# Attention values and denominators in one product, with the division between two 32x32 turns on VectorE

## The chip, the cores and the metric

The kernel runs on one core of one Trainium2 chip. The metric is the device time of one execution in microseconds (us). The engines are TensorE (PE in the profile, PEld for its weight loads), VectorE (DVE), ScalarE (ACT), GpSimd (POOL) and SyncE (SP), which here only issues transfers.

## The reference

One gated cross-attention layer and one mixture-of-experts layer, on 32 sequences of 64 tokens with 128 features, all in fp32:

```python
x = x + tanh(g_xattn) * attention(layernorm(x), ctx)   # 16 heads of 8 features
x = x + tanh(g_ffn) * ffn(layernorm(x))                 # 8 experts of 64, the best 2 by a router, and one shared of 128
# attention:
attn = softmax(einsum('bqhd,bkhd->bhqk', q, k) * 8 ** -0.5)
out = einsum('bhqk,bkhd->bqhd', attn, v).reshape(B, T_q, 128) @ w_o.T
```

## The kernel before

The 2048 tokens are 16 tiles of 128 tokens, two sequences each. A tile goes through two parts. The attention part: `projections` (queries, keys, values), `scores` (into the four banks of `ps_s`), on DVE `maximum` of each row and two `shift`s by it, on ScalarE two `exponentials` of eight heads each, on TensorE two `probs_transposed` of four 128x128 transposes each, on ScalarE two `copy_probs` into `pT`, then `weighted_values`, the division on DVE, `output_projection`, and `first_residual`. The feed-forward part: `second_stats`, `second_mean`, an inverse root on POOL, `second_norm` on ScalarE, `second_norm_transposed`, a split of the result into two fp32r parts (`copy_second_norm`, `second_norm_rest`), then `gate` and `up` in two halves of the features (three passes each), `tanh`, `gated`, `gated_up`, the router's picks on POOL, `weigh` on POOL, `products_transposed`, `copy_products`, `down` and `second_residual`, and a store by SP.

Every engine has its own order of work, written out by hand: a start (tiles 0 to 3), a loop `for s in range(4, 13)` of nine equal steps, and a tail. One step of the loop takes tile s through scores to the copied probabilities, tile s - 1 through values and output, tile s - 3 through gate and up, and tile s - 4 through weigh and down. Engines meet at semaphores only; a step waits where its input, or the place for its output, isn't ready. The banks are single: `scores(s + 1)` needs `pT_copied[1]` of tile s, and `output_projection` needs `oT_ready`. `keep_warm` issues products of zeros in places where TensorE would idle.

The probabilities in `pT` lie as [two heads x 64 keys, pair of heads, 128 queries] and are not divided. Before the change `weighted_values` (lines 667 to 686) makes two results in `ps_o`, both with features on the partitions and queries in the columns: the denominators `D` by 8 products of 128 columns with a matrix of ones from the constants, repeated over the 8 features of each head, and the values `O` by 16 products of 64 columns with `v_window`, which takes 32 of the 48 columns of `vx` so that two pairs of heads accumulate into one block of 32 partitions. `inverse_denominators` (line 483) takes the reciprocal of all 128 x 128 denominators, and `attention_output` (line 487) multiplies. Each fp32 matmul shows as two records.

## Time and profile before

| | us |
|---|---|
| median of 3 runs (145.22 to 146.18) | 145.24 |
| the profiled execution | 145.17 |
| its span in the profile | 143.4 |

| engine | busy, us | share of the span |
|---|---|---|
| PE | 130.9 | 91% |
| PEld | 112.7 | 79% |
| DVE | 116.5 | 81% |
| ACT | 94.8 | 66% |
| POOL | 92.3 | 64% |

The granted clock of TensorE is at its full level in all 40 slices of the span. The difference between the execution's time and its span is 1.8 us outside the instructions of the profile. A busy PE is one with a matmul in its pipeline; durations of matmuls overlap, so the chain of waits gives what each adds. Passes on one of the other engines can overlap by a little as well.

### The profile page before, as it was taken

What the parts mean: (1) busy time and instruction counts of PE and PEld (TensorE: products, weight loads), DVE (VectorE), ACT (ScalarE), POOL (GpSimd) and SP (SyncE); (2) the same over time, 40 slices, a digit from 0 to 9 for tenths busy, and PEclk for the clock granted to TensorE, in tenths of its full rate; (3) what the DMA queues carried; (4) which work ended last, traced back from release to release, by engine and by line L of the source; (5) the groups of instructions that cost most, each with busy time, mean ns of one, the idle gap of its engine ahead of it and who ended that gap; (6) DMA issues with size and microseconds to landing.
All of it is one profiled execution on the core that took longest, in us unless ns stands there. A gap on an engine that the chain in (4) does not pass through costs nothing.

```text
span 143.4 us, 4869 instructions
## 1 busy us (share of the span) xinstructions
PE 130.9 (91%) x1778; PEld 112.7 (79%) x1778; DVE 116.5 (81%) x331; ACT 94.8 (66%) x278; POOL 92.3 (64%) x214
## 2 busy tenths in 40 slices
PE   7968887999999999999999999999997998887963
PEld 7946664869897989898988989797986788776952
DVE  4296999999898979798989898988989597675660
ACT  2555976969677776869594949497945955644420
POOL 1061956579786959585858585858659786778220
PEclk9999999999999999999999999999999999999999
DMA  4991010001010102020101010100001000000010
GB/s 117 312 397 51 0 41 2 27 17 37 22 40 17 42 0 59 0 59 5 55 5 55 5 55 0 51 11 23 0 0 27 0 18 5 18 5 18 0 37 18
DMA packets 5638, 5.92 MB, mean 41 GB/s; under 512 B 624, under 2 KB 4848, under 8 KB 5616
## 3 DMA queue, kind: packets, MB, share of 16 engines
q1 hardware_dynamic: 5040, 4.70, 10.5%
q10 hardware_dynamic: 576, 0.92, 2.0%
q8 instruction: 14, 0.23, 0.7%
q14 instruction: 8, 0.07, 0.2%
HBM read 4.57 MB, written 1.05 MB: 39 GB/s over the span
## 4 chain that ended last, share of the span: by engine, by line
PE 56%; ACT 14%; DVE 12%; POOL 7%; issue 5%; DMA 4%; POOLq 0%; ACTq 0%; DVEq 0%
PE ps_o L745 9%; PE ps_s L663 5%; PE ps_o L676 4%; PE ps_s L652 4%; DMA ctx<-ctx_x 4%; ACT probs L307 4%; PE ps_s L734 4%; PE ps_g L705 4%; PE ps_u L705 3%; PE ps_o L683 3%; DVE row_max L471 3%; ACT pT L313 3%; PE ps_u L622 3%; DVE probs L478 2%; PE ps_g L706 2%
## 5 line engine op out<-in xcount | busy, mean ns | idle before, releaser
L307 ACT ACTIVATE probs<-probs,rstd 128x512 f32<-128x512 f32 x32 | 22.7, 718 | 9.1 <-DVE probs L478 9.0
L219 POOL TENSOR_TENSOR hw<-hu,rw 128x256 f32<-128x256 f32 (+1 forms) x31 | 22.2, 733 | 5.8 <-DVE rw L560 4.3
L471 DVE TENSOR_REDUCE row_max<-ps_s 128x16 f32<-128x1024 f32 x16 | 19.5, 1221 | 2.8 <-PE ps_s L652 1.9
L745 PE MATMUL ps_o<-we,hT 128*128 128x128 f32 x160 | 20.6, 276 | 0.3 <-ACT hT L338 0.3
L478 DVE TENSOR_TENSOR probs<-ps_s,row_max 128x512 f32<-128x512 f32 x32 | 20.8, 682 | 0.1
L526 DVE SCALAR_TENSOR_TENSOR sg<-th,ps_g 128x384 f32<-128x384 f32 (+1 forms) x32 | 15.4, 482 | 6.1 <-ACT th L328 6.0
L745 PEld LDWEIGHTS ps_o<-we,hT 128*128 128x128 f32 x160 | 19.2, 191 | 0.7 <-issue 0.6
L328 ACT ACTIVATE th<-ps_g 128x384 f32<-128x384 f32 (+1 forms) x32 | 14.2, 443 | 7.2 <-PE ps_g L707 7.0
L230 POOL TENSOR_TENSOR km<-kT,ca 128x512 f32<-128x512 f32 x15 | 15.6, 1042 | 4.6 <-ACT kT L284 4.6
L533 DVE TENSOR_TENSOR hu<-sg,ps_u 128x384 f32<-128x384 f32 (+1 forms) x32 | 15.5, 484 | 1.0
L485 DVE RECIPROCAL rden<-ps_o 128x128 f32<-128x128 f32 x16 | 15.1, 945 | 0.7 <-PE ps_o L683 0.7
L313 ACT COPY pT<-ps_s 128x512 f32<-128x512 f32 x28 | 15.6, 610 | 0.1
L663 PE MATMUL ps_s<-cb,probs 128*128 128x128 f32 x112 | 15.2, 275 | 0.4 <-ACT probs L307 0.3
L338 ACT COPY hT<-ps_s 128x384 f32<-128x384 f32 (+1 forms) x32 | 12.5, 435 | 3.6 <-PE ps_s L734 2.8
L297 ACT COPY vx<-ps_qkv 64x64 f32<-64x64 f32 x64 | 13.2, 207 | 0.6
L663 PEld LDWEIGHTS ps_s<-cb,probs 128*128 128x128 f32 x112 | 12.5, 141 | 1.0 <-ACT probs L307 0.8
L734 PE MATMUL ps_s<-cb,hw 128*128 128x128 f32 x80 | 12.5, 274 | 0.9 <-DVE hw L219 0.8
L705 PE MATMUL ps_g<-we_lo,x2h 128*128 128x384 f32 (+1 forms) x32 | 12.7, 396 | 0.5 <-DVE sg L526 0.5
L425 POOL TENSOR_SCALAR pick<-cb,top_atf,top_p 128x8 f32<-128x8 f32 x30 | 11.8, 402 | 1.6
L705 PE MATMUL ps_u<-we_lo,x2h 128*128 128x392 f32 (+1 forms) x32 | 11.7, 366 | 0.4 <-DVE x2l L508 0.4
L414 POOL TENSOR_TENSOR den<-e,pows 128x1 f32<-128x1 f32 x15 | 2.9, 192 | 14.1 <-ACT e L332 14.1
L652 PE MATMUL ps_s<-km,qT 32*64 32x256 f32 x256 | 11.0, 399 | 0.3 <-ACT pT L313 0.2
(91 smaller groups left out, 317.5 us busy)
## 6 DMA issues: line engine op xcount, KB each, us to landing
ctx<-ctx_x SPq DMA_DIRECT2D x14, 128.0 KB, 2.4
out<-x_all SPq DMA_DIRECT2D x16, 64.0 KB, 1.5
we<-w_ffn SPq DMA_DIRECT2D x1, 576.0 KB, 8.4
we<-w_ffn SPq DMA_DIRECT2D x1, 388.0 KB, 7.4
x_all<-x SPq DMA_DIRECT2D x1, 384.0 KB, 5.9
x_all<-x ACTq DMA_DIRECT2D x1, 384.0 KB, 7.8
ca<-consts_a SPq DMA_DIRECT2D x1, 258.0 KB, 3.4
ctx<-ctx_x ACTq DMA_DIRECT2D x2, 128.0 KB, 4.8
```

The costliest lines, as they stand in the source:

```text
L219: eng.tensor_tensor(hw[:, part[f]].rearrange("p (e f) -> p e f", f=FE), hu[:, part[f]].rearrange("p (e f) -> p e f", f=FE), rw[:, e0:e1].r ...
L230: eng.tensor_tensor(km[:, t % 2, :, :, :], keys, mask, ALU.mult).then_inc(km_ready, 1)
L307: act.activation(half, half, ACT.Exp, scale=rstd1[:, t:t + 1]).then_inc(probs_ready[c], 1)
L313: act.copy(pT[:, 4 * c:4 * c + 4, :], pT_bank(t, c).rearrange("p (c t) -> p c t", t=P)).then_inc(pT_copied[c], 1)
L471: dve.tensor_reduce(row_max[:].rearrange("p (q h) -> p q h", h=4), ps_s[:, :, 0:4 * SEQ].rearrange("p q (h k) -> p q h k", k=SEQ), AX.X, A ...
L478: dve.tensor_tensor(probs[:, t % 2, heads, :].rearrange("p (q h) k -> p q h k", h=4), ps_s[:, 2 * c:2 * c + 2, 0:4 * SEQ].rearrange("p q ( ...
L533: dve.tensor_tensor(hu[:, part[f]], sg[:, part[f]], ps_u[:, 0:width[f]], ALU.mult) \
L652: mm = pe.matmul(ps_s[cols, quad, 0:4 * SEQ].rearrange("p (h k) -> p h k", k=SEQ), qT[rows, t % 2, cols], km[rows, t % 2, b, :, :], start= ...
L663: mm = pe.transpose(pT_bank(t, c)[:, P * i:P * (i + 1)], probs[:, t % 2, h:h + 2, :].rearrange("p h k -> p (h k)"), ident)
L705: pe.matmul(out_cols, x2h[:], we_lo[:, cols], start=True, stop=False)
L734: mm = pe.transpose(hT_bank(f)[:, P * i:P * (i + 1)], hw[:, P * c:P * (c + 1)], ident)
L745: mm = pe.matmul(Y2, hT[:, c, :], we[:, E_D + P * c:E_D + P * (c + 1)], start=(c == 0), stop=(c == CHUNKS - 1))
```

## The change

`D`, its products and its matrix of ones go. `vx` has 32 columns for each pair of heads: 16 of values, two of ones (one for the rows of each head, set once at the start by two fills), 14 of zeros. One product of a pair then gives 16 rows of values, two rows of denominators and 14 of zeros in a block of 32 partitions, without accumulation over pairs, and `PV` lays the results out so that each 32 x 32 block holds one pair and 32 queries. On DVE, `values_turned` transposes each 32 x 32 block of the 256 columns from PSUM into `pv`, where queries now lie on the partitions; `inverse_denominators` takes the reciprocal of 16 columns (two for each of 8 pairs of heads and half sequences); `divided_values` multiplies 128 columns by them; `attention_output` transposes the 32 x 32 blocks again into `oT`. TensorE's `down` waits for the first turn instead of `oT_ready`. In the loop the four DVE passes take the place of the two, with `router_logits` between the reciprocal and the division, `gated(s - 3, 0)` between the division and the second turn, and `gated_up(s - 3, 0)` ahead of `router_max`. The other engines' loops keep their order. The orders of start and tail are written anew on all four engines. The constants are 32 KB smaller.

The diff, with the start and tail orders cut to the lines that the prediction speaks of:

```diff
-B_ID, B_IOTA, B_ONES, B_GATES, B_BIAS, B_O, B_END = 0, 128, 136, 200, 202, 210, 338
+B_ID, B_IOTA, B_GATES, B_BIAS, B_O, B_END = 0, 128, 136, 138, 146, 274
...
-        vx = sbuf("vx", [P, 2, SEQS * QUADS, 2, 48])
+        vx = sbuf("vx", [P, 2, SEQS * QUADS, 2, 32])
         row_max = sbuf("row_max", [P, HEADS])
         probs = sbuf("probs", [P, 2, HEADS, SEQ])
         pT = sbuf("pT", [P, PAIRS, P])
-        rden = sbuf("rden", [P, P])
+        pv = sbuf("pv", [P, PAIRS, 32])
+        rden = sbuf("rden", [P, PAIRS, 2])
+        attn = sbuf("attn", [P, PAIRS, 2, HD])
         oT = sbuf("oT", [P, P])
         st2 = sbuf("st2", [P, 6])
...
-        O, Y2, Y1, D = (ps_o[:, P * i:P * (i + 1)] for i in range(4))
+
+
+        PV = ps_o[:, 0:2 * P].rearrange("p (b k c i) -> p b c k i", b=SEQS, k=2, c=2)
+        Y2, Y1 = ps_o[:, 2 * P:3 * P], ps_o[:, 3 * P:4 * P]
...
+        pv_ready, pv_turned = sem("pv_ready"), sem("pv_turned")
+        rden_done, attn_done = sem("rden_done"), sem("attn_done")
...
-        def v_window(slot, b, pair):
-            c = pair % 2
-            return vx[:, slot, QUADS * b + pair // 2, :, :].rearrange("p c w -> p (c w)")[:, 32 * c:32 * c + 32]
...
-            act.wait_ge(vx_zeroed, 1)
+            act.wait_ge(vx_set, 1)
...
-            copy_values(2); copy_probs(1, 0); copy_probs(1, 1); copy_keys(3); exponentials(2, 0); exponentials(2, 1)
-            copy_probs(2, 0); copy_queries(3); second_norm(0); copy_probs(2, 1); copy_second_norm(0); copy_values(3)
-            tanh(0, 0); exponentials(3, 0); exponentials(3, 1); copy_keys(4); copy_queries(4); copy_probs(3, 0)
-            tanh(0, 1); second_norm(1); copy_probs(3, 1); top_ratio(0); copy_values(4)
+            copy_values(1); exponentials(0, 0); exponentials(0, 1); copy_keys(2); copy_probs(0, 0); copy_queries(2)
+            round_weights(0); copy_probs(0, 1); round_weights(1); exponentials(1, 0); exponentials(1, 1)
+            copy_values(2); copy_probs(1, 0); copy_probs(1, 1); copy_keys(3); copy_queries(3); exponentials(2, 0)
+            exponentials(2, 1); copy_values(3); copy_probs(2, 0); second_norm(0); copy_probs(2, 1); copy_keys(4)
...
-            first_inverse_roots(0); masked_keys(pool, 1); masked_keys(pool, 2); split_weights(0); split_weights(1)
-            masked_keys(pool, 3); second_inverse_root(0); first_inverse_roots(1); second_inverse_root(1)
-            masked_keys(pool, 4); top_share(0)
+            first_inverse_roots(0); masked_keys(pool, 1); masked_keys(pool, 2); split_weights(1); split_weights(0)
+            masked_keys(pool, 3); second_inverse_root(0); masked_keys(pool, 4); first_inverse_roots(1)
+            second_inverse_root(1); top_share(0)
...
             dve.memset(vx[:], 0.0).then_inc(vx_zeroed, 1)
+            dve.wait_ge(vx_zeroed, 1)
+            for h2 in range(2):
+                ones = dve.memset(vx[SEQ * h2:SEQ * (h2 + 1), :, :, :, 2 * HD + h2:2 * HD + h2 + 1], 1.0)
+            ones.then_inc(vx_set, 1)
...
+            def values_turned(t):
+                dve.wait_ge(pv_ready, t + 1)
+                dve.transpose(pv[:].rearrange("p j r -> p (j r)"), ps_o[:, 0:2 * P]).then_inc(pv_turned, 1)
+
             def inverse_denominators(t):
-                dve.wait_ge(pv_ready, t + 1)
-                dve.reciprocal(rden[:], D).then_inc(rden_done, 1)
+                dve.wait_ge(pv_turned, t + 1)
+                dve.reciprocal(rden[:], pv[:, :, 2 * HD:2 * HD + 2]).then_inc(rden_done, 1)
+
+            def divided_values(t):
+                dve.wait_ge(rden_done, t + 1)
+                dve.tensor_tensor(attn[:], pv[:, :, 0:2 * HD].rearrange("p j (h d) -> p j h d", d=HD),
+                                  rden[:].rearrange("p j (h o) -> p j h o", o=1).broadcast_to([P, PAIRS, 2, HD]),
+                                  ALU.mult).then_inc(attn_done, 1)
 
             def attention_output(t):
-                dve.wait_ge(rden_done, t + 1)
-                dve.tensor_tensor(oT[:], O, rden[:], ALU.mult).then_inc(oT_ready, 1)
+                if t >= 1:
+                    dve.wait_ge(y1_ready, t)
+                dve.wait_ge(attn_done, t + 1)
+                dve.transpose(oT[:], attn[:].rearrange("p j h d -> p (j h d)")).then_inc(oT_ready, 1)
...
+                values_turned(s - 1)
                 inverse_denominators(s - 1)
+                router_logits(s - 3)
+                divided_values(s - 1)
+                gated(s - 3, 0)
                 attention_output(s - 1)
-                router_logits(s - 3)
-                gated(s - 3, 0)
+                gated_up(s - 3, 0)
                 router_max(s - 3)
-                gated_up(s - 3, 0)
...
+            gated(10, 0); gated_up(10, 0); first_residual(12); second_stats(12); gated(10, 1); gated_up(10, 1)
+            second_mean(12); router_index(10); second_residual(9); second_norm_rest(11); maximum(14); gated(11, 0)
+            shift(14, 0); shift(14, 1); values_turned(13); router_logits(11); inverse_denominators(13)
+            gated_up(11, 0); divided_values(13); router_max(11); attention_output(13); gated(11, 1)
+            first_residual(13); gated_up(11, 1); second_stats(13); router_index(11); second_mean(13)
...
+            gated_up(13, 0); divided_values(15); router_index(13); gated(13, 1); attention_output(15)
+            gated_up(13, 1); second_norm_rest(14); first_residual(15); second_stats(15); second_mean(15)
...
-                for c in range(2):
-                    for quad in range(QUADS):
-                        pe.matmul(D[32 * quad:32 * quad + 32, :], cb[:, B_ONES + 32 * c:B_ONES + 32 * (c + 1)],
-                                  pT[:, 2 * quad + c, :], start=(c == 0), stop=(c == 1), tile_position=(0, 32 * quad))
                 for b in range(SEQS):
                     cols = slice(SEQ * b, SEQ * (b + 1))
                     for c in range(2):
                         for quad in range(QUADS):
-                            pair = 2 * quad + c
-                            mm = pe.matmul(O[32 * quad:32 * quad + 32, cols], v_window(t % 2, b, pair), pT[:, pair, cols],
-                                           start=(c == 0), stop=(c == 1), tile_position=(0, 32 * quad))
+                            mm = pe.matmul(PV[32 * quad:32 * quad + 32, b, c, :, :], vx[:, t % 2, QUADS * b + quad, c, :],
+                                           pT[:, 2 * quad + c, cols].rearrange("p (k i) -> p k i", k=2),
+                                           start=True, stop=True, tile_position=(0, 32 * quad))
...
-                pe.wait_ge(oT_ready, issued["values"])
+                pe.wait_ge(pv_turned, issued["values"])
...
-            keep_warm(4, ps_o); projections(2); probs_transposed(0, 0); scores(1); probs_transposed(0, 1)
+            projections(2); keep_warm(4, ps_o); probs_transposed(0, 0); scores(1); probs_transposed(0, 1)
...
-            second_norm_transposed(0); scores(3); up(0, 0); output_projection(1); gate(0, 0); weighted_values(2)
-            projections(4); probs_transposed(3, 0); gate(0, 1); probs_transposed(3, 1); output_projection(2)
-            up(0, 1)
+            projections(4); second_norm_transposed(0); output_projection(1); scores(3); weighted_values(2); up(0, 0)
+            gate(0, 0); probs_transposed(3, 0); gate(0, 1); probs_transposed(3, 1); output_projection(2); up(0, 1)
...
-            second_norm_transposed(10); scores(13); projections(14); gate(10, 0); up(10, 0); weighted_values(12)
...
-            down(10); up(12, 1); second_norm_transposed(13); weighted_values(14); gate(13, 0); up(13, 0)
-            products_transposed(11, 0); probs_transposed(15, 0); products_transposed(11, 1); output_projection(14)
-            probs_transposed(15, 1); gate(13, 1); down(11); up(13, 1); products_transposed(12, 0)
-            second_norm_transposed(14); weighted_values(15); gate(14, 0); up(14, 0); products_transposed(12, 1)
-            output_projection(15); products_transposed(13, 0); gate(14, 1); products_transposed(13, 1); down(12)
-            up(14, 1); second_norm_transposed(15); pe.wait_ge(pT_copied[1], n_tiles); keep_warm(2, s_banks[1])
...
+            scores(13); second_norm_transposed(10); weighted_values(12); projections(14); gate(10, 0); up(10, 0)
...
+            second_norm_transposed(13); down(11); gate(13, 0); weighted_values(15); up(13, 0)
+            products_transposed(12, 0); gate(13, 1); products_transposed(12, 1); up(13, 1)
+            second_norm_transposed(14); output_projection(15); gate(14, 0); up(14, 0); products_transposed(13, 0)
+            gate(14, 1); up(14, 1); second_norm_transposed(15); pe.wait_ge(pT_copied[1], n_tiles)
+            keep_warm(2, s_banks[1]); down(12); up(15, 0); products_transposed(13, 1); gate(15, 0); down(13)
+            products_transposed(14, 0); gate(15, 1); products_transposed(14, 1); up(15, 1); down(14)
+            products_transposed(15, 0); products_transposed(15, 1); down(15)
...
-    for c in range(2):
-        for d in range(HD):
-            consts_b[r, B_ONES + 32 * c + 16 * c + HD * (r // SEQ) + d] = 1
```

## Rows read from the trace of the kernel before

**Rows 1.** The windows view: a middle step, and the tail up to 131.2 us; busy us by engine
```profile
67.41:74.95 7.54, 7.54 (x109) 6.58 (x109) 6.74 (x20) 5.56 (x17) 5.53 (x13) 1.00 0.10 29
97.60:131.20 33.60, 30.29 (x416) 26.15 (x416) 27.87 (x80) 21.06 (x60) 25.35 (x65) 1.00 0.04 10
```

**Rows 2.** The chain of waits in a middle step: start us, length us, what
```profile
69.03 0.57 PE ps_o L676 x16
...
72.74 0.22 PE ps_o L692 x2
...
73.32 0.36 PE ps_u L705
...
73.67 0.12 PE ps_u L706
...
73.91 1.11 PE ps_o L745 x10
```

**Rows 3.** Timelines of that step: start us, length us, engine, line, instruction
```profile
68.20 1.23 DVE L471 TENSOR_REDUCE row_max<-ps_s 128x16 f32<-128x1024 f32 x1
...
69.54 1.28 DVE L478 TENSOR_TENSOR probs<-ps_s,row_max 128x512 f32<-128x512 f32 x2
...
70.32 0.73 ACT L307 ACTIVATE probs<-probs,rstd 128x512 f32<-128x512 f32 x1 [0.93 <-DVE probs L478]
...
70.74 0.95 DVE L485 RECIPROCAL rden<-ps_o 128x128 f32<-128x128 f32 x1
...
70.95 0.47 ACT L328 ACTIVATE th<-ps_g 128x384 f32<-128x384 f32 x1
...
71.32 0.71 ACT L307 ACTIVATE probs<-probs,rstd 128x512 f32<-128x512 f32 x1
...
71.72 0.29 DVE L489 TENSOR_TENSOR oT<-ps_o,rden 128x128 f32<-128x128 f32 x1
...
71.93 0.16 DVE L513 TENSOR_TENSOR logits<-ps_u,cb 128x8 f32<-128x8 f32 x1
...
72.00 0.55 DVE L526 SCALAR_TENSOR_TENSOR sg<-th,ps_g 128x384 f32<-128x384 f32 x1
...
72.58 0.39 PE L692 MATMUL ps_o<-cb,oT 128*128 128x128 f32 x2
...
72.68 0.56 DVE L533 TENSOR_TENSOR hu<-sg,ps_u 128x384 f32<-128x384 f32 x1
...
73.86 0.41 ACT L328 ACTIVATE th<-ps_g 128x256 f32<-128x256 f32 x1
...
75.28 0.34 DVE L564 SCALAR_TENSOR_TENSOR x_all<-ps_o,g_half,x_all 128x128 f32<-128x128 f32 x1
...
72.08 0.20 PEld L663 LDWEIGHTS ps_s<-cb,probs 128*128 128x128 f32 x2
```

**Rows 4.** Groups by line and shape, all of the execution: busy us, mean ns
```profile
L533 DVE TENSOR_TENSOR hu<-sg,ps_u 128x256 f32<-128x256 f32 x16 | 6.7, 417 | 0.5
...
L544 DVE RECIPROCAL top_p<-den 128x1 f32<-128x1 f32 x1 | 0.2, 156 | 0.0
```

**Rows 5.** Timeline of the start
```profile
8.53 1.06 PE L622 MATMUL ps_o<-zeros 128*128 128x128 f32 x8
...
11.41 0.49 PE L632 MATMUL ps_qkv<-ca,ctx 128*128 128x128 f32 x2 [1.83 <-DMA ctx<-ctx_x]
...
23.09 0.86 ACT L297 COPY vx<-ps_qkv 64x64 f32<-64x64 f32 x4
...
29.63 0.69 PE L652 MATMUL ps_s<-km,qT 32*64 32x256 f32 x16 [0.19 <-ACT pT L313]
```

**Rows 6.** Timeline of the tail
```profile
124.50 0.30 PE L701 MATMUL ps_g<-cb,x2ln 128*128 128x128 f32 x1 [0.44 <-ACT x2ln L318]
...
127.28 0.28 DVE L489 TENSOR_TENSOR oT<-ps_o,rden 128x128 f32<-128x128 f32 x1
...
127.70 0.46 PE L692 MATMUL ps_o<-cb,oT 128*128 128x128 f32 x2 [0.40 <-DVE oT L489]
```

More of the change, by code:

```diff
@@ L606, in _ @@
[L606 to L609 removed]
+            second_residual(8); maximum(13); second_norm_rest(10); shift(13, 0); values_turned(12); shift(13, 1)
@@ L775, in _ @@
                 down(s - 4)
-            second_norm_transposed(10); scores(13); projections(14); gate(10, 0); up(10, 0); weighted_values(12)
-            products_transposed(9, 0); gate(10, 1); probs_transposed(13, 0); probs_transposed(13, 1)
-            products_transposed(9, 1); output_projection(12); up(10, 1); second_norm_transposed(11); projections(15)
-            scores(14); gate(11, 0); down(9); up(11, 0); gate(11, 1); weighted_values(13); up(11, 1)
-            second_norm_transposed(12); products_transposed(10, 0); probs_transposed(14, 0); probs_transposed(14, 1)
@@ new lines, in _ @@
+            probs_transposed(13, 0); products_transposed(9, 0); products_transposed(9, 1); output_projection(12)
+            probs_transposed(13, 1); gate(10, 1); up(10, 1); down(9); second_norm_transposed(11); scores(14)
+            gate(11, 0); up(11, 0); weighted_values(13); gate(11, 1); projections(15); products_transposed(10, 0)
+            probs_transposed(14, 0); products_transposed(10, 1); up(11, 1); output_projection(13)
+            probs_transposed(14, 1); second_norm_transposed(12); down(10); scores(15); up(12, 0); gate(12, 0)
```

79 lines of the change are left out of this document (36 added, 43 removed).

## Prediction

> **What bounds the kernel now.** I read the busy time by stage first (is an engine full?), then the chain of waits of one step of the middle, the timeline of the same step (who arrives last at each handover), and last the timelines of the start and the end. The middle is nine equal steps (tiles 4 to 12, scores(4) at 29.63 us [rows 5] to about 97.5) of 7.54 us each. In one TensorE is busy all the time, DVE for 6.74 us, ScalarE for 5.56 [rows 1]; the chain of waits there is TensorE from end to end [rows 2]. That looks like a step bounded by TensorE's work, in which 0.57 us of removed products would come off whole. The timeline says otherwise [rows 3]: the second exponential of the step ends at 72.03, and the weight load of the fifth transpose of the probabilities, the first that needs it, starts at 72.08. TensorE is full, but it arrives at this place just as ScalarE does. Ahead of it a second chain runs from the same scores: row maximum from 68.20, the two shifts from 69.54, exponential, tanh, exponential to 72.03. It holds no product that the change takes away.
>
> In the tail TensorE is idle for a tenth of the time until 131.2 [rows 1]; there single waits set the order, such as the one before tile 14's transpose [rows 6].
>
> **The change part by part, in a middle step.** Times are those of the step in [rows 3].
>
> TensorE. The 8 denominator products (16 records) go, 0.57 us of the chain [rows 2]. The value products keep their number and size, so no change. One wait after the exponentials shrinks too: the first pass of the 256-column "up" takes 0.36 us of the chain and the next 0.12 [rows 2], because it waits for `hu`, which starts at 72.68 [rows 3]. That is 0.24 us.
>
> DVE. Out: a reciprocal of 128 columns, 0.95 us, and a multiplication, 0.29 [rows 3]. In: a turn of 256 columns out of PSUM, a reciprocal of 16, a multiplication of 128, a turn of 128. Reciprocal: one column takes 0.156 us and 128 take 0.945, so 6.2 ns a column and 0.25 us for 16 [rows 3, 4]. Multiplication: as now, 0.29. No row shows a turn. It does no arithmetic, so the nearest rows are the passes of 256 and 128 columns, 0.42 and 0.29 us [rows 3, 4]; the lower end is the fixed part of 0.156 each, the upper the only slower rate that a row has, the reciprocal's 6.2 ns a column: 1.7 and 0.95 us. I take 0.42 and 0.29. The lower end would save the 0.08 us of waiting below, 0.7 in the middle; the upper is a rival. Sum in 1.25, out 1.24: DVE's work is even.
>
> The Trainium skill, "VectorE: DVE Perf Modes", section on the three transpose paths, gives 311 ns for 128×128 in bf16 and says nothing of fp32. By it both turns would be some 0.02 us dearer, `oT` 0.05 us later, and the whole 0.5 us longer, 144.0 us as an estimate; no row here shows it.
>
> DVE in order. A pass starts 0.08 us before the one ahead of it ends if it needs nothing of it (shifts to 70.82, reciprocal at 70.74), and 0.03 after if it does (reciprocal to 71.69, `oT` at 71.72) [rows 3]. So: turn 70.74 to 71.16; reciprocal 71.19 to 71.44; router logits, now in between, to 71.52; division 71.48 to 71.77; gate (0.55 us; its tanh ends at 71.4) 71.69 to 72.24; second turn 72.16 to 72.45. Now `oT` is done at 72.01. TensorE's output product starts at 72.58, right behind the transposes [rows 3]. A product that did wait for `oT`, in the tail, started 0.14 us after its end (127.56 to 127.70) [rows 6], so this one would at 72.60. It has no cover left: 0.02 late, and I add 0.06 for starting from a standstill. `hu` then runs from 72.37, 0.3 us earlier than now, which is what removes the 0.24 us wait. The router maximum moves behind `hu` (to 73.0); the ratio on ScalarE asks for it only near 73.7, after the probability copies. `first_residual` waits for the later product and ends near 73.5, still ahead of the gate pass that waits for a tanh from 73.86 [rows 3].
>
> Sum of a step: the 0.57 us falls ahead of the exponential and turns into waiting there. What is left is 7.54 − 0.24 + 0.08 = 7.38. A second loop has nothing to do with TensorE: row maximum 68.20, exponentials, ScalarE's full queue up to the tanh of 73.86, two passes, the residual from 75.28 to 75.63, next maximum at 75.55 at the earliest [rows 3]: 7.35. Both agree, so nine steps give 9 × 0.16 = **1.4 us**.
>
> **Start.** Four warming products (8 records, 1.06 us with the run-out of the last, 0.9 without) stood in the idle time before the third context tile landed; they now stand behind its projections, which wait for that transfer until 11.41 [rows 5]. So transpose and scores of tiles 0 and 1 come 0.9 us later, and so do their maximum and shifts. The shorter way from `pT` to `oT` (0.57 less on TensorE, 0.1 more in waits between four dependent passes instead of two) gives 0.45 back at tile 0. Then `copy_values(3)`, 0.86 us [rows 5], moves ahead of `copy_probs(2, 0)` on ScalarE, and scores(3) waits for those copies. POOL's weight splits now wait for both roundings, some 1.7 us later; the keys of tile 3 queued behind them are not wanted before 23 us, nor the weights before tile 0's norm. The smaller constants (32 KB less) and the smaller clear of `vx` (1024 instead of 1536 columns plus two short fills) lie under the first transfers: nothing. Carried through by hand, scores(4) comes 0.6 us later (0 to 1.2): **+0.6**.
>
> **Tail.** Tile 15's value products now stand behind tile 14's norm transpose, which waits 0.44 us for ScalarE, until 124.50 [rows 6]; in the new order they come before it, so tile 15 gets ahead. Four tiles also lose 0.57 us each on TensorE, where it is 10% idle [rows 1], so half of 2.3 at most counts. Against it: `down(12)`, 1.11 us [rows 2], moves behind tile 15's norm transpose and before its "up", where about 0.7 isn't hidden by the norm's own copies, and products_transposed(13, 1) adds 0.2. By hand tile 15's residual comes 1.8 us earlier, and 0.9 is left at the end: **−0.9** (−2.3 to +0.5).
>
> Sum: +0.6 − 1.4 − 0.9 = −1.7. The profiled execution took 145.17 us, the median of the runs is 145.24: **143.5 us**.
>
> **Rivals.**
> *TensorE's work is the bound after all.* Then a step loses 0.57 + 0.24 us, nine times 7.3, and with the ends 137.6. For: TensorE is busy throughout [rows 1, 2]. Against: the load follows the exponential by 0.05 us, and a handover inside DVE alone takes 0.03 [rows 3], so there is no slack left; `oT` and the second loop would each have to be misread too. Chance 0.03.
> *The ends give what TensorE loses there.* Start 0, tail −2.3, middle −1.4: 141.5. For: tile 15's way is freed of a wait and four tiles of a product [rows 6]. Against: the warming products' new place [rows 5]. Chance 0.17.
> *The turns are dear (slower).* A turn at two passes per column takes 0.69 and 0.42 us; `oT` comes 0.4 us later, and the output product waits for it in every tile, with everything behind it (the two last passes of the up and gate halves, the down product, the next scores). The step is 7.78, +2.1 for the middle, and with the ends (+0.3 for their seven tiles' waits beyond the sum above) 147.3. It decides from 0.16 us a tile (middle even) and costs 1% from about 0.35. For: nothing covers `oT`, and fp32 may not run at one column a cycle. Against: every pass of rows 3 but the reciprocal does. At the reciprocal's rate it would be above 165; I give that 0.01 and leave it out. Chance together 0.13.
> *The new orders of the ends give nothing or cost.* Start +1.2, tail +0.5, middle −1.4: 145.5. The warming products behind the transfer are a plain loss; the tail can't be read with certainty. Chance 0.25.
> My forecast, 142.5 to 144.4: 0.42.
>
> That the change doesn't remove the products it names isn't open: the diff deletes the loop.
>
> **How the numbers follow.** A measurement of this kernel tells about 1% (1.45 us) from no change, so 143.8 is the line. Below it lie the two rivals that gain more (0.20), 0.31 of the forecast's 0.42 and 0.02 of the rival with costly ends: faster 0.53. Slower by 1% (above 146.7): 0.11 of the dear turns' 0.13 and 0.02 of the costly ends: 0.13. Same: the rest, 0.34. The range of 8 in 10 leaves out TensorE's case and the far half of the one at 141.5 below, and most of the dear turns above: 141.2 to 146.2.
>
> **What would show it.** In the profile after: a step of 7.38 us; TensorE idle about 0.5 us before the probability transposes, put down to ScalarE's exponential; the first 256-column "up" without its wait; turns of 0.42 and 0.29 us; the output product waiting for `oT`; scores(4) after 30 us; tile 15's output product, at 127.70 now, more than 1 us earlier. A turn above 0.6 us, or a step under 7.2, makes me wrong, the first towards slower.

## The result, and the profile after

The changed kernel takes 146.45 us (median of 17 runs) where the kernel before takes 145.33 (17 runs beside it): ratio 1.0086 with an interval of 1.0054 to 1.0118. It is slower by nearly 1%; 143.5 was forecast. Its profiled execution took 146.21 us, with a span of 144.4; before, 145.17 and 143.4. So the two profiles differ by 1.0 us in the same direction, and they can be compared place by place. Medians count every execution; a ratio leaves out those more than 1.5% above the fastest of the same kernel. Ten of the 17 executions after have TensorE's granted clock at 1.00 or 0.997 over the span and took 146.1 to 146.6 us; of the seven at 0.985 to 0.988, one took 146.1 and six took 147.6 to 148.4, and that second level appears in some experiments too. The 10 at full clock have a median of 146.3.

The steps show the work of each part. The row maximum of a tile (L471 before, L477 after) marks the same point of every step, and the last residual marks the end:

| starts, us | before | after | after - before |
|---|---|---|---|
| maximum of tile 1 | 13.51 | 14.11 | +0.60 |
| maximum of tile 2 | 17.52 | 19.53 | +2.01 |
| maximum of tile 4 | 30.41 | 32.52 | +2.11 |
| maximum of tile 12 | 90.84 | 92.07 | +1.23 |
| last residual | 141.06 | 142.12 | +1.06 |

The start costs 2.1 us (forecast +0.6), the eight steps between tiles 4 and 12 give back 0.88 (a step is 7.54 and 7.45 us long from the second of them on), and the tail gives 0.17 (forecast −0.9).

Timeline of the changed kernel's start, VectorE and GpSimd (start us, length us, engine, line, instruction, and in brackets the idle time before it with what ended it; a row with x2 is two instructions):

```profile
16.05 3.06 POOL L393 TENSOR_TENSOR we_lo<-we,we_hi 128x512 fp32r<-128x512 f32 x2 [2.44 <-ACT we_hi L281]
...
17.05 0.25 DVE L495 RECIPROCAL rden<-pv 128x16 f32<-128x16 f32 x1
17.34 1.92 DVE L499 TENSOR_TENSOR attn<-pv,rden 128x128 f32<-128x128 f32 x1
19.29 0.31 DVE L507 STREAM_TRANSPOSE oT<-attn 128x128 f32<-128x128 f32 x1
19.53 1.19 DVE L477 TENSOR_REDUCE row_max<-ps_s 128x16 f32<-128x1024 f32 x1
```

The division of tile 0 takes 1.92 us, and everything behind it on VectorE is 1.6 us late, the maximum of tile 2 first. It ends at 19.26, 0.15 after the second of GpSimd's two weight splits, which runs from 17.29 to 19.11. The reciprocal of the same kernel runs beside the same splits in its usual 0.25 us. The timeline of the kernel before holds the counterpart: there the splits ran from 14.70 to 17.78, and the multiplication that started at 17.31 among them took 0.29 us.

```profile
14.70 3.08 POOL L391 TENSOR_TENSOR we_lo<-we,we_hi 128x776 fp32r<-128x776 f32 x2
...
17.31 0.29 DVE L489 TENSOR_TENSOR oT<-ps_o,rden 128x128 f32<-128x128 f32 x1
```

What differs is where the operands lie: the old multiplication read one from PSUM (`ps_o`), the new one reads both from SBUF (`pv`, `rden`), as the splits do.

TensorE at the start of the changed kernel, which answers to [rows 5]:

```profile
11.12 0.49 PE L655 MATMUL ps_qkv<-ca,ctx 128*128 128x128 f32 x2 [1.67 <-DMA ctx<-ctx_x]
...
11.89 1.06 PE L645 MATMUL ps_o<-zeros 128*128 128x128 f32 x8
12.79 0.60 PE L686 MATMUL ps_g<-cb,probs 128*128 128x128 f32 x4
```

The warming products (L645) now stand between the transfer and the transposes, 0.9 us that the transfer used to hide, as forecast. The maximum of tile 1 is only 0.6 later, because in this profile the transfer let TensorE go on at 11.12, 0.29 earlier than before (11.41 [rows 5]): that part is luck.

A middle step. The chain of waits of the changed kernel (start us, length us, what), which answers to [rows 2]:

```profile
69.70 1.23 DVE row_max L477
70.93 0.21 DVE x2l L526
...
71.18 0.44 PE ps_g L724
...
73.14 1.09 PE ps_s L686 x8
74.23 0.36 PE ps_o L711 x2
...
74.94 0.12 PE ps_u L724
```

And its timeline, which answers to [rows 3]:

```profile
72.24 0.44 DVE L491 STREAM_TRANSPOSE pv<-ps_o 128x256 f32<-128x256 f32 x1
...
72.81 0.71 ACT L309 ACTIVATE probs<-probs,rstd 128x512 f32<-128x512 f32 x1
...
73.00 0.30 DVE L499 TENSOR_TENSOR attn<-pv,rden 128x128 f32<-128x128 f32 x1
...
73.57 0.42 PEld L686 LDWEIGHTS ps_s<-cb,probs 128*128 128x128 f32 x4 [0.23 <-ACT probs L309]
73.68 0.30 DVE L507 STREAM_TRANSPOSE oT<-attn 128x128 f32<-128x128 f32 x1
...
74.13 0.46 PE L711 MATMUL ps_o<-cb,oT 128*128 128x128 f32 x2
```

The chain is no longer TensorE's alone: the row maximum and `x2l` behind it are on it. The weight load of the fifth transpose waits 0.23 us for the second exponential, which ends at 73.52; it loads at 73.57. The pass of "up" on 256 columns (L724 at 74.94) costs 0.12, its wait is gone. The output product (L711) costs 0.36 where it cost 0.22: it starts 0.15 after the second turn ends at 73.98. The turns take 0.44 and 0.30 us, the division 0.30. Yet TensorE counts as busy for 7.38 of the 7.45 us (windows view, columns as in [rows 1]):

```profile
68.19:75.64 7.45, 7.38 (x95) 6.05 (x94) 6.66 (x20) 5.56 (x19) 5.63 (x14) 1.00 0.09 28
```

The tail. Timeline of the changed kernel from tile 15's mean to its "up":

```profile
128.23 0.18 DVE L522 BATCH_NORM_AGGREGATE mv<-st 128x2 f32<-128x6 f32 x1
...
128.47 0.83 POOL L221 TENSOR_TENSOR hw<-hu,rw 128x384 f32<-128x384 f32 x1
...
129.25 0.19 POOL L407 TENSOR_TENSOR ve<-mv,pows 128x1 f32<-128x1 f32 x1
...
132.24 1.28 PE L764 MATMUL ps_o<-we,hT 128*128 128x128 f32 x10
...
133.27 0.43 PE L724 MATMUL ps_u<-we_lo,x2h 128*128 128x392 f32 x1
```

Counted from each kernel's maximum of tile 12, tile 15's output product (at 126.91, before at 127.70 [rows 6]) comes 2.0 us earlier than before (36.86 to 34.84), its `x2l` 0.8 earlier (41.03 to 40.27), and the last residual 0.2 earlier (50.22 to 50.05). The head start is real and is given back in two places: between residual and `x2l`, where GpSimd begins the inverse root at 129.25 although the mean is there at 128.41, and behind `x2l`, where `down(12)` stands ahead of "up".

### The profile page after: what moved, and what is told of

Its sections match the earlier page's. It is cut to its first block, busy times and chain, and to the rows that moved or that the text cites. A ratio compares the mean times of both kernels' runs of the same rounds, so it can differ in the third digit from the quotient of the medians.

```text
span 144.4 us, 4406 instructions
## 1 busy us (share of the span) xinstructions
PE 128.9 (89%) x1522; PEld 106.0 (73%) x1522; DVE 117.1 (81%) x365; ACT 94.1 (65%) x278; POOL 93.3 (65%) x214
## 3 DMA queue, kind: packets, MB, share of 16 engines
HBM read 4.54 MB, written 1.05 MB: 39 GB/s over the span
## 4 chain that ended last, share of the span: by engine, by line
PE 46%; DVE 26%; ACT 12%; issue 7%; POOL 4%; DMA 3%; ACTq 0%; DVEq 0%; POOLq 0%
DVE row_max L477 10%; PE ps_o L764 10%; PE ps_s L686 7%; PE ps_s L753 5%; DVE probs L484 4%; PE ps_s L675 4%; PE ps_g L724 4%; DMA ctx<-ctx_x 3%; ACT probs L309 3%; PE ps_u L645 3%; PE ps_o L711 2%; ACT hT L340 2%; ACT th L330 2%; PE ps_g L726 2%; PE ps_g L725 2%
## 5 line engine op out<-in xcount | busy, mean ns | idle before, releaser
L477 DVE TENSOR_REDUCE row_max<-ps_s 128x16 f32<-128x1024 f32 x16 | 19.5, 1216 | 1.5 <-PE ps_s L675 1.0
L686 PE MATMUL ps_s<-cb,probs 128*128 128x128 f32 x112 | 17.1, 279 | 2.3 <-ACT probs L309 2.2
L753 PE MATMUL ps_s<-cb,hw 128*128 128x128 f32 x80 | 13.0, 281 | 2.7 <-DVE probs L484 1.2
L724 PE MATMUL ps_g<-we_lo,x2h 128*128 128x384 f32 (+1 forms) x32 | 12.7, 398 | 1.0 <-DVE x2l L526 0.3
L753 PEld LDWEIGHTS ps_s<-cb,hw 128*128 128x128 f32 x80 | 8.8, 140 | 5.5 <-DVE probs L484 2.9
L701 PE MATMUL ps_o<-pT,vx 128*32 128x64 f32 x512 | 10.5, 222 | 0.8 <-ACT pT L315 0.3
L724 PE MATMUL ps_u<-we_lo,x2h 128*128 128x392 f32 (+1 forms) x32 | 11.0, 343 | 0.2
```

What stands on the lines that cost most here:

```text
L477: dve.tensor_reduce(row_max[:].rearrange("p (q h) -> p q h", h=4), ps_s[:, :, 0:4 * SEQ].rearrange("p q (h k) -> p q h k", k=SEQ), AX.X, A ...
L686: mm = pe.transpose(pT_bank(t, c)[:, P * i:P * (i + 1)], probs[:, t % 2, h:h + 2, :].rearrange("p h k -> p (h k)"), ident)
L724: pe.matmul(out_cols, x2h[:], we_lo[:, cols], start=True, stop=False)
L753: mm = pe.transpose(hT_bank(f)[:, P * i:P * (i + 1)], hw[:, P * c:P * (c + 1)], ident)
```

## The experiments

The theory after the result: (1) the slow division is a contest with GpSimd's splits over SBUF operands; (2) the warming products cost the rest of the start; (3) in the middle the removed TensorE work was no bound, as forecast, and the output product's wait takes back part of the gain; (4) the new tail orders are worth something. Each has a rival below.

**a1_split_waits**: the second split waits for the first division.

```diff
                 pool.wait_ge(we_hi_ready, i + 1)
+                if i == 0:
+                    pool.wait_ge(attn_done, 1)
```

> The changed kernel, but POOL's second weight split (776 columns) also waits for the first division on DVE. Theory (the first division, which now reads both operands from SBUF, stands still while POOL's split runs): the division of tile 0 takes 0.3 us instead of 1.92, the maximum of tile 2 comes 1.6 us earlier, and the execution is 1.0 to 1.6 us shorter than the changed kernel's 146.2. Rival (the first division is slow for another reason, such as being the first of its form): it still takes about 1.9 us and the time is unchanged within 0.2.

Measured: 145.13 us (4 runs: two at 144.35 with the full clock, two at 145.9 and 146.0 with a mean of 0.988), ratio 0.998 (0.9921 to 1.0039). Its profiled execution has a span of 142.6, 1.8 under the changed kernel's, both at full clock; 1.5 of it is there by the maximum of tile 2, the rest in the tail, where tile 12's division takes 0.29 instead of 0.59. GpSimd and VectorE at tile 0's division:

```profile
16.16 1.28 POOL L395 TENSOR_TENSOR we_lo<-we,we_hi 128x512 fp32r<-128x512 f32 x1 [2.16 <-ACT we_hi L281]
...
17.45 0.29 DVE L501 TENSOR_TENSOR attn<-pv,rden 128x128 f32<-128x128 f32 x1
...
17.89 1.82 POOL L395 TENSOR_TENSOR we_lo<-we,we_hi 128x776 fp32r<-128x776 f32 x1 [0.45 <-DVE attn L501]
```

The division lies in the gap between the two splits and takes 0.29 us. The maximum of tile 4 starts at 31.00, which is 0.59 later than before: with the standing division gone, the start costs what was forecast for it (+0.6), or 0.7 if the 0.15 us is added by which the transfer released TensorE earlier than before (11.26 against 11.41).

**a2_rden_psum**: the reciprocals lie in 16 columns of PSUM, nothing is reordered; `down`, whose columns these share a bank with, waits for the second turn.

```diff
-        rden = sbuf("rden", [P, PAIRS, 2])
+        rden = ps_o[:, 0:2 * PAIRS].rearrange("p (j h) -> p j h", h=2)
...
-                pe.wait_ge(pv_turned, issued["values"])
+                pe.wait_ge(oT_ready, issued["values"])
```

> The changed kernel, with the 16 reciprocals written to PSUM (in the turned values' own columns) instead of SBUF, so that the division has one operand in each; the down product waits for the second turn again. Theory (two SBUF operands are what POOL holds up): tile 0's division takes 0.3 us although POOL's split runs as before, tile 12's 0.3 instead of 0.59, and 1.0 to 1.6 us go. Rival (any pass of DVE on SBUF is held up): 1.9 us as before, time unchanged. The step of the middle stays at 7.46 within 0.05 in both.

Measured: 146.09 us (4 runs, 144.49 to 147.63), ratio 1.0009 (0.9947 to 1.007); the one at full clock is that of 144.49, 1.8 under the changed kernel's 146.3 at full clock. The timelines:

```profile
17.81 3.07 POOL L393 TENSOR_TENSOR we_lo<-we,we_hi 128x512 fp32r<-128x512 f32 x2 [3.76 <-ACT we_hi L281]
...
19.30 0.29 DVE L499 TENSOR_TENSOR attn<-pv,ps_o 128x128 f32<-128x128 f32 x1
```

Here the division does run beside a split, from 19.30 inside the splits' 17.81 to 20.88, and takes 0.29. In the pass itself only the place of one operand differs from the changed kernel, so it is neither the splits' presence nor the size of the pass: it is that both inputs lie in SBUF. Tile 12's division shows the same a second time. In the changed kernel it takes 0.59 beside GpSimd's weighing, and again ends 0.14 after it:

```profile
101.93 1.41 POOL L221 TENSOR_TENSOR hw<-hu,rw 128x384 f32<-128x384 f32 x2
...
102.89 0.59 DVE L499 TENSOR_TENSOR attn<-pv,rden 128x128 f32<-128x128 f32 x1
```

In a2 it takes 0.29, at 103.20, inside a weighing from 102.21 to 103.62. With a1 this settles cause (1). The Trainium skill, "SBUF — State Buffer", section "Who interferes with whom", states it as a rule: a VectorE instruction with two SBUF inputs contends with a GpSimd instruction that reads SBUF, and the order of issue decides which of the two stands still. The rows agree with it, 1.92 us with two inputs and 0.29 with one. They show GpSimd losing too: its small pass beside the divisions of tiles 4 to 11 (`shift<-mv,rstd`, one column) takes 0.45 to 0.47 in the changed kernel, and 0.34 in a2 and in the kernel before.

The time itself did not come down as expected, because the profiled execution (and others of this kernel) shows a second thing at the start, TensorE's clock:

```profile
11.48 0.49 PE L655 MATMUL ps_qkv<-ca,ctx 128*128 128x128 f32 x2 [2.38 <-DMA ctx<-ctx_x]
...
12.38 1.91 PE L645 MATMUL ps_o<-zeros 128*128 128x128 f32 x8
```

and in the windows view (columns as in [rows 1]):

```profile
12.00:14.00 2.00, 2.00 (x12) 2.00 (x11) 0.70 (x7) 0.27 (x1) 0.98 (x1) 0.53 0.14 39
```

After 2.38 us without a product the granted clock is 0.53 of full speed on average from 12 to 14 us, close to the lower level of 1.2 GHz instead of 2.4; the products of zeros take 1.91 us instead of 1.06 and the maximum of tile 1 starts at 16.07 instead of 14.11. Of these 1.96 us the transfer, which landed 0.36 later than in the changed kernel's profile, explains 0.36; 1.6 are left for the clock. The changed kernel's own second level lies 1.6 us up as well (146.3 to about 147.9), so it is probably the same thing, but none of its executions at that level was profiled.

**a6_warm_first**: the changed kernel with the warming products back ahead of tile 2's projections.

```diff
-            projections(2); keep_warm(4, ps_o); probs_transposed(0, 0)
+            keep_warm(4, ps_o); projections(2); probs_transposed(0, 0)
```

> The changed kernel with the four warming products back ahead of tile 2's projections. Theory (they stood in the idle time before the context transfer; behind it they delay tiles 0 and 1 by about 0.6 us, and with the wait left bare TensorE's clock falls to half in some executions, for some 2 us more): no execution above 147, the median 0.3 to 0.9 us under the changed kernel's 146.45; tile 0's division still 1.9 us or, with its start moved, a bit less. Rival (the delay is absorbed by tile 0's division standing still): median unchanged within 0.2, but the slow executions gone.

Measured: 145.46 us (12 runs, 145.2 to 146.5), ratio 1.0003 (0.9977 to 1.003). In its profile the maximum of tile 1 starts at 13.29 and the division still takes 1.92 us. The zeros run from 8.89 to 9.95, and the projections behind them have 1.24 us to wait, not 1.67:

```profile
11.19 0.49 PE L655 MATMUL ps_qkv<-ca,ctx 128*128 128x128 f32 x2 [1.24 <-DMA ctx<-ctx_x]
```

Their place is worth 0.9 us against the changed kernel's executions at full clock, and all 12 executions have a clock of 0.997 or 1.00. Cause (2) holds. The place of the zeros bears on the clock as well: with them behind the projections 19 of 33 executions (the changed kernel, a1 to a4) have a mean clock below 0.99, with them ahead 4 of 50 (a6 to a10), and of these only the one in a9 took longer (147.2 us); the three in a8 lost nothing. So the place makes the fall much rarer and doesn't exclude it. The length of the wait alone doesn't decide: a7, with the same order, waited 1.69 us there and kept its clock.

**a7_psum_and_warm**: both repairs together.

> The changed kernel with both: reciprocals in PSUM and the warming products ahead of the projections. Theory (the two losses of the start are separate): 143.9 to 144.6, scores of tile 4 at 29.0 to 30.0 us instead of 31.66. Rival (one hides the other): no better than 145.

Measured: **143.79 us** (6 runs, 143.39 to 144.81) beside 145.28, ratio 0.9899 (0.9862 to 0.9936). This version beats both kernels. The maximum of tile 4 starts at 30.37 (before: 30.41), that of tile 12 at 89.90, the last residual at 139.69: start 0.0, middle −0.9, tail −0.4.

**a8_old_start_psum**: a2 with the start of the kernel before on all four engines.

```diff
-            copy_values(2); copy_probs(1, 0); copy_probs(1, 1); copy_keys(3); copy_queries(3); exponentials(2, 0)
-            exponentials(2, 1); copy_values(3); copy_probs(2, 0); second_norm(0); copy_probs(2, 1); copy_keys(4)
+            copy_values(2); copy_probs(1, 0); copy_probs(1, 1); copy_keys(3); exponentials(2, 0); exponentials(2, 1)
+            copy_probs(2, 0); copy_queries(3); second_norm(0); copy_probs(2, 1); copy_second_norm(0); copy_values(3)
```

(and the orders of GpSimd, VectorE and TensorE in the same way.)

> The reciprocals lie in PSUM as in a2_rden_psum, and the start is issued on all four engines in the order of the kernel before (the two turns and the division put in where the reciprocal and the product were); loop and tail are those of the changed kernel. Theory: of the start's loss only the standing division and the place of the warming products were real, the rest of the new order is worth nothing: row maximum of tile 4 within 0.3 us of 30.37 (its start with both repaired), execution within 0.3 us of 143.8. Rival 1: the new order was needed for the longer passes of the vector engine: maximum of tile 4 at 31 us or later, execution 144.4 us or more. Rival 2: the new order itself costs (the copy of tile 3's values ahead of tile 2's probabilities): maximum of tile 4 before 30.0 us, execution under 143.5 us.

Measured: 144.28 us (10 runs, 144.02 to 145.24) beside 145.35, ratio 0.9905 (0.9878 to 0.9932); maximum of tile 4 at 30.62. The maximum is within the 0.3 us of the theory, the time 0.5 above a7's, just outside. From the maximum of tile 1 to that of tile 4 a8 takes 17.20 us, a7 16.76 and the kernel before 16.90. So there is no further loss in the new order of the start, but a gain of 0.4 us, which the theory had put at nothing; that a8's maximum of tile 4 is only 0.25 later than a7's is owed to a transfer that landed 0.26 earlier.

**b1_before_no_products**: the kernel before without its denominator products for tiles 3 to 11 (the denominators of those tiles are left over from tile 2).

```diff
-                for c in range(2):
+                for c in range(2 if t < 3 or t > 11 else 0):
```

> The kernel before with the denominator products of tiles 3 to 11 left out (their reciprocals read what tile 2 left). Theory (TensorE meets the second exponential with no slack, so removed work ahead of it turns into waiting): the step of 7.54 falls by 0.1 at most, total within 0.9 us of 145.3. Rival (TensorE's work is the bound, as its busy share says): the step falls by 0.57 us to 6.97, total about 140.2.

Measured: 145.03 us (10 runs) beside 145.28, ratio 0.9986 (0.9965 to 1.0007). Two row maxima of its middle and the transposes between:

```profile
68.30 1.23 DVE L471 TENSOR_REDUCE row_max<-ps_s 128x16 f32<-128x1024 f32 x1
...
71.41 0.71 ACT L307 ACTIVATE probs<-probs,rstd 128x512 f32<-128x512 f32 x1
...
72.17 0.42 PEld L663 LDWEIGHTS ps_s<-cb,probs 128*128 128x128 f32 x4 [0.24 <-ACT probs L307]
...
75.84 1.23 DVE L471 TENSOR_REDUCE row_max<-ps_s 128x16 f32<-128x1024 f32 x1
```

The step is 7.54 us, as it was with the products. The 0.57 us that the chain gave them bought nothing; TensorE waits instead, 0.24 us of it for the second exponential, which ends at 72.12.

**a4_products_back**: the changed kernel with 8 products of 128 columns a tile put back on TensorE, their result unused.

```diff
                 pe.wait_ge(pT_copied[1], t + 1)
+                for c in range(2):
+                    for quad in range(QUADS):
+                        pe.matmul(Y1[32 * quad:32 * quad + 32, :], cb[:, B_ID + 32 * c:B_ID + 32 * (c + 1)],
+                                  pT[:, 2 * quad + c, :], start=True, stop=True, tile_position=(0, 32 * quad))
```

> The changed kernel with 8 products of 128 columns for each tile put back (they give nothing that is used). Theory (TensorE has about 0.4 us of waiting for the second exponential in each middle step): the step grows from 7.46 by 0.1 to 0.2 us, total +1 to +3 us. Rival (TensorE's work is the bound): the step grows by 0.57 us, total +7.

Measured: 149.65 us (4 runs, 147.64 to 150.34), ratio 1.0205 (1.0135 to 1.0274). From the second step of the middle on, none of that is there:

```profile
65.95 1.23 DVE L477 TENSOR_REDUCE row_max<-ps_s 128x16 f32<-128x1024 f32 x1
...
69.33 0.93 PEld L686 LDWEIGHTS ps_s<-cb,probs 128*128 128x128 f32 x8
...
73.40 1.22 DVE L477 TENSOR_REDUCE row_max<-ps_s 128x16 f32<-128x1024 f32 x1
```

The step is 7.45 us with the products as without; the eight loads of the transposes run through without a wait. The theory had 0.1 to 0.2 us a step, the rival 0.57. The extra time is elsewhere. The maximum of tile 1 starts at 17.35, 3.24 later than in the changed kernel: TensorE got its third context tile at 12.76 instead of 11.12, and the clock was at 0.85, 0.50 and 0.80 from 12 to 18 us (two-microsecond windows). From the maximum of tile 2 to the end the products do cost 1.05 us: 0.2 up to tile 4, 0.44 up to tile 12, all of it in the first two steps (7.81 and 7.48 instead of 7.37 and 7.44), and 0.41 in the tail (50.46 instead of 50.05). That fits the one execution at full clock, 147.64, which is 1.3 above the changed kernel's.

**b2_before_double**: the kernel before with those products issued twice for tiles 3 to 11.

```diff
+                for c in range(2 if 3 <= t <= 11 else 0):
+                    for quad in range(QUADS):
+                        pe.matmul(D[32 * quad:32 * quad + 32, :], cb[:, B_ONES + 32 * c:B_ONES + 32 * (c + 1)],
+                                  pT[:, 2 * quad + c, :], start=(c == 0), stop=(c == 1), tile_position=(0, 32 * quad))
```

> The kernel before with its 8 products of denominators issued twice for tiles 3 to 11 (same result, 0.57 us more on TensorE at the same place). Theory: in the kernel before TensorE reached the transposes of the probabilities just as the second exponential ended, with no time to spare, so removing work there gave nothing, but adding 0.57 us makes the step longer by about that: 7.54 to 8.0 or 8.1 us, row maximum of tile 12 about 4 us later, execution 149 to 150 us. Rival: the chain over the vector and scalar engines sets the step alone and TensorE has room elsewhere in the step: step 7.54 to 7.65 us, execution 145.3 to 146.3 us.

Measured: 147.5 us (4 runs) beside 145.35, ratio 1.0126 (1.009 to 1.0162). The step is 7.74 or 7.75 us, between theory and rival. Its chain of waits:

```profile
70.11 0.57 PE ps_o L676 x16
70.69 0.44 PE ps_o L680 x16
...
73.38 0.87 PE ps_s L663 x8
...
74.83 0.12 PE ps_u L709
```

The second set adds 0.44 to the chain, not 0.57; and "up" (L709 at 74.83) costs 0.12 where it cost 0.36 [rows 2], since its wait for `hu` takes up 0.24 of the delay. 0.44 − 0.24 = 0.20, the measured difference. So more work on TensorE does lengthen the step and less doesn't shorten it: the kernel before stood just where TensorE's work and the way over the exponentials meet. So (3) is shown from both sides. The theory's figure was a miss: it had the whole 0.57 in the step and 149 to 150 us.

**a9_output_in_gap**: a7 with, in the loop, the second turn ahead of the gate's pass, and the output product between the two halves of the transposes.

```diff
                 divided_values(s - 1)
-                gated(s - 3, 0)
                 attention_output(s - 1)
+                gated(s - 3, 0)
...
                 probs_transposed(s, 0)
-                probs_transposed(s, 1)
                 output_projection(s - 1)
+                probs_transposed(s, 1)
```

> The kernel with both (reciprocals in PSUM, warming first), and in the middle the second turn ahead of the gate pass on DVE and the output product between the two groups of probability transposes on TensorE. Theory (the step is one loop: scores, maximum, shifts, exponentials, second group of transposes, output product, gate and up halves, down, scores; an output product of 0.36 us leaves it for TensorE's wait in front of the second exponential): the step falls from 7.46 to 7.3 to 7.4, where ScalarE's and DVE's own loop of about 7.33 holds it; total 0.5 to 1.4 us under the kernel with both. Rival (the gate pass, now 0.3 us later, holds up the gate and up halves): step 7.46 or more.

Measured: 145.37 us (12 runs), ratio 1.0027 (0.9997 to 1.0057); step 7.65 us. The rival had the number right, but another wait shows up than the one it named: the output product waits for the second turn, and the second half of the transposes stands behind it until 72.94.

```profile
72.64 0.46 PE L711 MATMUL ps_o<-cb,oT 128*128 128x128 f32 x2 [0.28 <-DVE oT L507]
...
72.94 0.60 PE L686 MATMUL ps_s<-cb,probs 128*128 128x128 f32 x4
```

**a10_turn_before_gate**: a7 with the first of these two edits alone.

> The kernel with reciprocals in PSUM and warming products ahead (143.8 us), and in the loop the second turn issued before the gate's product of the first half, not after it. Theory: the output product's wait for the second turn (about 0.14 us of a step) was on the path and goes, the gate's product is 0.3 us later and has that to spare: step 7.45 to 7.31 us, execution 142.7 us. Rival 1: what the second turn gains the gate's product loses: up and down wait for its outcome or the expert sums come later, step 7.45 to 7.65 us, execution 143.8 to 145.4 us.

Measured: 145.27 us (10 runs), ratio 0.9994 (0.9971 to 1.0017); step 7.65 us again, so this edit alone loses 0.2 a step. Its chain of waits runs over VectorE:

```profile
72.15 0.06 DVE oT L507
...
72.39 0.53 DVE sg L544
...
73.03 0.57 DVE hu L551
...
73.64 0.39 PE ps_u L724
```

The rival was right. The turn ahead of the gate's pass makes "up" wait for `hu` again (0.39 instead of 0.12), which is more than the output product's 0.14; the two rows give 0.13 of the 0.20 and leave the rest open. It follows that a9's second edit, whose wait is on its own chain, made the step no longer than the first edit alone. The place that the change gave the second turn, behind the gate's pass, is the better one of the two.

**a3_old_tail**: the changed kernel with the tail orders of the kernel before, the two turns and the division put in.

```diff
-            top_picks(9); router_weights(9); second_inverse_root(11); weigh(pool, 9, 0); weigh(pool, 9, 1)
+            second_inverse_root(11); top_picks(9); router_weights(9); weigh(pool, 9, 0); weigh(pool, 9, 1)
```

(and so on to the end, on all four engines.)

> The changed kernel with the tail's orders of the kernel before on all four engines (the four passes of the division side by side where the two were). Theory (the new tail order gives back what its shorter way gains, by the inverse root of tile 15 behind a weighing on POOL and the down product of tile 12 before tile 15's up product): from the scores of tile 13 to the end it takes the 45.6 us that both kernels take, less 0.5 to 1.5, total 0.5 to 1.5 us under the changed kernel. Rival (the new order is the better one for the new work): 0.5 us or more longer.

Measured: 149.84 us (4 runs), ratio 1.0303 (1.027 to 1.0335). The rival was right, the new order is the better one. Its profiled execution lost some 2 us at the start, 0.4 of it to a later transfer and the rest to the lower clock; from the maximum of tile 12 to the last residual it takes 51.91 us where the changed kernel takes 50.05. The new tail orders are worth 1.9 us beside the new passes. A large part of it may be the contest again: the divisions of tiles 12 to 14 take 0.70, 0.70 and 0.94 us there, together 1.2 us more than the 0.59, 0.28 and 0.29 of the changed kernel. The old orders with the reciprocals in PSUM weren't tried, so what the orders are worth by themselves is open.

**a11_root_first**: a7 with GpSimd's inverse root of tile 15 ahead of the weighing of tile 13.

```diff
-            weigh(pool, 12, 1); top_share(13); top_picks(13); router_weights(13); weigh(pool, 13, 0)
-            second_inverse_root(15); top_share(14); weigh(pool, 13, 1); top_picks(14); router_weights(14)
+            weigh(pool, 12, 1); top_share(13); top_picks(13); router_weights(13); second_inverse_root(15)
+            weigh(pool, 13, 0); top_share(14); weigh(pool, 13, 1); top_picks(14); router_weights(14)
```

> The kernel with reciprocals in PSUM and warming products ahead (143.8 us), and in the tail GpSimd takes tile 15's inverse root before the weighing of tile 13's first half, not after it. Theory: the normalized last tile is late because its inverse root is queued behind that weighing (mean ready 125.96 us, root begun 126.69 us there): tile 15's transposes come up to 0.7 us earlier than 129.21 us and the execution is 0.3 to 0.6 us shorter. Rival: the weighing then ends 1.2 us later, TensorE's transposes of tile 13's products wait for it (they began at 126.88 us), and everything behind them on TensorE moves by 0.5 to 1.2 us: execution 144.2 to 144.9 us.

Measured: 146.15 us (10 runs, 144.59 to 147.71), ratio 0.9974 (0.993 to 1.0018). The rival was right, and more than that:

```profile
127.98 0.52 PE L753 MATMUL ps_s<-cb,hw 128*128 128x128 f32 x3 [1.71 <-POOL hw L221]
...
131.17 2.13 PE L764 MATMUL ps_o<-we,hT 128*128 128x128 f32 x10
```

```profile
130.00:132.00 2.00, 1.93 (x9) 1.96 (x10) 0.65 (x2) 0.27 (x1) 1.39 (x3) 0.50 0.00 0
```

TensorE stands 1.71 us for tile 13's weighed products, tile 15's transpose comes at 130.07 and not before a7's 129.21, and the granted clock is at half from 130 to 132 us: ten products of `down` take 2.13 us where a7 has 1.28. The four executions that kept the full clock took 144.6 to 145.2, 0.8 to 1.4 above a7. The queue in front of the inverse root is where the delay is seen, but taking it away costs more than it gives.

## Why the prediction was wrong

It was wrong in its sign. By its own steps:

- **Middle, −1.4 forecast.** The mechanism was right and one term too small. The 0.57 us of products turned into waiting (b1: step unchanged), "up" lost its wait of 0.24, the turns cost 0.44 and 0.30 (forecast 0.42 and 0.29), the reciprocal 0.25. The output product's standstill was priced at 0.02 + 0.06 and costs 0.14: 7.54 − 0.24 + 0.14 = 7.44, against 7.38 forecast and 7.45 measured. That is 0.6 us over nine steps. "TensorE idle about 0.5 us" came as waits of the weight loads in three pieces of 0.2, ahead of the gate, of the transposed products and of the fifth transpose, not in one.
- **Start, +0.6 forecast, +2.1 measured.** This is the step that failed. "Multiplication: as now, 0.29" was taken from a pass with one operand in PSUM, and the new pass has two in SBUF. Beside a split of GpSimd it took 1.92. The +0.6 itself came out: a1, in which the division doesn't stand, is 0.59 late at tile 4. A little luck is in that: 0.15 is the transfer's, and the 0.45 that tile 0's shorter way was to give back shows as 0.12 between the maxima of tiles 1 and 4 (16.78 us in a1, 16.90 before). The passage on the start was also where the stand could have been seen: it moved GpSimd's splits 1.7 us later and priced only who waits for their results, not what they would run beside.
- **The warming products** were priced at 0.9 us of delay, which is what they cost (by a6 0.8 at tile 1's maximum and 0.9 in the time; 0.6 in the table above, with a transfer that landed 0.29 earlier than before). That their new place lets the granted clock fall in some executions, for another 1.6 us (shown in a2, inferred for the changed kernel), was not thought of.
- **Tail, −0.9 forecast, −0.2 measured.** Tile 15 gets ahead by 2.0 us, more than the 1.8 worked out, but less of it survives. The standing division is in this too: tile 12's takes 0.59 beside GpSimd's weighing, and without it (a1, a7) the tail is 49.75 and 49.79 us instead of 50.05, so −0.45. The rest of the forecast's −0.9 is lost, as the timeline reads, at the queue of GpSimd and at `down(12)`; no run shows how much at which. a11 shows that moving the first isn't free; a different place for `down(12)` wasn't tried.
- **Rivals.** "The new orders of the ends give nothing or cost" (145.5) had the place right, and stated the start's loss at 1.2 at most. "The turns are dear" was false: 0.44 and 0.30. That a pass would be slowed by another engine was in none of them.

With the two faults out (a7: 143.79 us) the sum comes out near the forecast of 143.5, with start 0.0, middle −0.9 and tail −0.4 in place of +0.6, −1.4 and −0.9. That the total is so near is chance: the start came out 0.6 better than forecast, the middle and the tail together 1.0 worse.

## What to carry to other kernels

Before taking a duration over to a new instruction, compare where its operands lie: a VectorE pass whose inputs move from PSUM to SBUF can stand still until a GpSimd instruction beside it has ended (here up to 1.6 us), and a small operand put into PSUM takes it out of that. A busy share of 100% doesn't say that an engine's work is the bound; take its work away and add to it, and see which of the two moves the step. Here filling products that keep TensorE going belonged in front of a transfer that it waits for, not behind it: that saved 0.9 us and made falls of the clock rare.

## What the runs showed of the hardware

- A VectorE division of 128 x 128 with both inputs in SBUF took 1.92 us beside a GpSimd split of 776 columns (1.72 in a4) and 0.57 to 0.94 beside shorter passes that it overlapped for long enough to see (the changed kernel, a3, a6), against 0.29 alone. Each time it ended 0.14 or 0.15 after the GpSimd pass. With one input in PSUM it took 0.29 beside the same passes (a2).
- A GpSimd pass of one column took 0.45 to 0.47 us beside such a division (the changed kernel, tiles 4 to 11) and 0.34 beside one with an input in PSUM (a2).
- 32 x 32 turns of fp32 took 0.44 us for 128 x 256 out of PSUM and 0.30 to 0.31 for 128 x 128 in SBUF; a reciprocal of 16 columns took 0.25.
- TensorE's granted clock fell to its lower level after it had stood for 2.38 us (a2), 2.67 us (a3), 2.58 us (a4), and 1.71 us with a further wait of 0.86 us soon behind (a11); it stayed up after 1.67 us (the changed kernel's profile), 1.69 us (a7) and 1.83 us [rows 5].
